# Normalisation statistics and scaling placed per row tile, rotation per half, in a statically scheduled Macaron block

**Trace summary.** The page is one execution under the profiler, slowest core; times in us unless marked ns, Lnnn a source line. Parts: engine busy times, 40 slices in busy tenths (PEclk is TensorE's granted clock), DMA queues, the critical chain, the costliest instruction groups (busy, mean ns, idle before and its releaser), DMA issues.

```text
span 863.6 us, 17536 instructions
## 1 busy us (share of the span) xinstructions
PE 823.4 (95%) x6400; PEld 561.6 (65%) x6400; DVE 614.7 (71%) x1257; ACT 548.5 (64%) x1064; POOL 391.6 (45%) x428
## 2 busy tenths in 40 slices
PE   6999999998999999999999999999999989999996
PEld 5788887776655555655555565555555447987885
DVE  5566568694998898878888878888979604554542
ACT  3666664544657867666867747677667986655642
POOL 2768785547043363360362542331233325665553
PEclk8999999998999999999999999999999999999998
DMA  9800323104584474552454734553551110010001
GB/s 315 309 2 30 113 69 119 39 3 84 155 230 136 96 187 125 163 147 82 108 133 149 186 76 139 115 115 83 164 125 42 41 52 26 25 49 25 25 25 50
DMA packets 65794, 89.78 MB, mean 104 GB/s; under 512 B 19756, under 2 KB 31404, under 8 KB 65452
## 3 DMA queue, kind: packets, MB, share of 16 engines
q1 hardware_dynamic: 65564, 88.57, 37.1%
q10 hardware_dynamic: 144, 0.07, 0.0%
HBM read 45.52 MB, written 40.76 MB: 100 GB/s over the span
## 4 chain that ended last, share of the span: by engine, by line
PE 73%; DVE 13%; ACT 9%; issue 2%; POOL 2%; DMA 1%; SPq 1%; DVEq 0%; POOLq 0%; ACTq 0%
PE psum L872 15%; PE psum L977 13%; PE psum L935 10%; PE psum L841 10%; PE psum L898 9%; PE psum L960 9%; DVE NP L1196 4%; ACT PT L1083 3%; DVE SH L1196 3%; PE psum L851 3%; PE psum L945 2%; PE psum L858 2%; ACT XN L1018 2%; DVE ST L1111 1%; ACT G_f L1037 1%
## 5 line engine op out<-in xcount | busy, mean ns | idle before, releaser
L1083 ACT ACTIVATE PT<-psum 128x512 f32<-128x512 f32 (+2 forms) x640 | 306.7, 585 | 131.4 <-PE psum L960 131.0
L1196 DVE TENSOR_REDUCE NP<-psum 128x1 f32<-128x512 f32 (+2 forms) x448 | 260.3, 643 | 31.1 <-PE psum L945 22.0
L1299 POOL TENSOR_SCALAR_AFFINE_SELECT PT<-PT 128x512 f32<-128x512 f32 x128 | 80.5, 636 | 217.6 <-ACT PT L1083 217.5
L960 PE MATMUL psum<-Q,K 50*128 50x512 f32 (+2 forms) x768 | 147.2, 411 | 10.8 <-ACT PT L1083 7.9
L935 PE MATMUL psum<-K,Q 48*128 48x512 f32 (+2 forms) x768 | 146.8, 408 | 4.2 <-DVE SH L1196 1.3
L872 PE MATMUL psum<-XH,WG_f 128*128 128x512 f32 x352 | 144.3, 410 | 5.2 <-DVE HF_f L1147 3.7
L977 PE MATMUL psum<-PT,V 128*32 128x512 f32 (+3 forms) x1536 | 145.2, 496 | 0.2 <-ACT PT L1083 0.2
L872 PE MATMUL psum<-XL,WG_f 128*128 128x512 f32 x352 | 139.9, 397 | 0.0
L1256 POOL TENSOR_TENSOR HL_f<-HF_f,HH_f 128x512 fp32r<-128x512 f32 x80 | 102.6, 1292 | 72.4 <-ACT HH_f L1047 72.3
L1147 DVE SCALAR_TENSOR_TENSOR HF_f<-psum,US,G_f 128x512 f32<-128x512 f32 x96 | 71.2, 749 | 73.4 <-PE psum L872 32.5
L1196 DVE TENSOR_REDUCE SH<-psum 128x2 f32<-128x256 f32 (+2 forms) x192 | 102.5, 590 | 16.2 <-PE psum L945 15.3
(11 more groups left out here) (78 smaller groups left out, 1106.4 us busy)
## 6 DMA issues: line engine op xcount, KB each, us to landing
zd<-ZH SPq DMA_DIRECT2D x32, 512.0 KB, 4.9
Q<-zd SPq DMA_DIRECT2D x64, 192.0 KB, 4.0
K<-zd SPq DMA_DIRECT2D x64, 192.0 KB, 5.1
zd<-ZL SPq DMA_DIRECT2D x16, 512.0 KB, 4.9
od<-OS SPq DMA_DIRECT2D x32, 256.0 KB, 3.4
OC<-od SPq DMA_DIRECT2D x32, 128.0 KB, 2.7
SC<-rd_ SPq DMA_DIRECT2D x32, 128.0 KB, 2.9
out<-X SPq DMA_DIRECT2D x16, 256.0 KB, 2.1
```

The source lines that it names most:

```text
L960: ins = tn.matmul(dst, K[k][r, p, j * P:(j + 1) * P], Q[k][r, p, 512 * c2 + base:512 * c2 + 512], start=True, stop=True)
L1083: sc.activation(dst, src, ACT.Exp, scale=0.25).then_inc(S["act_exp"], 1)
L1196: ve.tensor_reduce(out=acc, in_=src, axis=AX, op=ALU.max, negate=True).then_inc(S["dve_max"], 1)
L1299: gp_.affine_select(out=pt, in_=pt, compare_op=ALU.is_ge, fill=0.0, base=0, pattern=[[0, 4], [1, P]], channel_multiplier=-1).then_inc(S["p ...
```

**Timings so far.**

| what | value |
| --- | --- |
| median of three runs | 862.66 us |
| the profiled execution | 865.6 us |
| its span in the trace | 863.6 us |
| TensorE busy | 823.4 us (95%), 6400 matmuls |
| VectorE busy | 614.7 us (71%) |
| ScalarE busy | 548.5 us (64%) |
| GpSimd busy | 391.6 us (45%) |
| mean granted TensorE clock | 0.987 |
| chain that ended last, by engine | PE 73%, DVE 13%, ACT 9%, issue 2%, POOL 2% |

**Task.**

```python
def layernorm(x):                      # over the last axis, eps 1e-5
    return (x - mean(x)) / sqrt(var(x) + eps)

def ffn(x):                            # 256 -> 704 -> 256
    g = (x @ gate_w.T) * gate_s
    u = (x @ up_w.T) * up_s
    return ((silu(g) * u) @ down_w.T) * down_s

def attn(x):                           # 16 heads of 16, causal
    q, k, v = heads(x @ Wq.T), heads(x @ Wk.T), heads(x @ Wv.T)
    q = q * cos + rotate_half(q) * sin
    k = k * cos + rotate_half(k) * sin
    att = softmax(q @ k.T / 4 + causal_mask)
    return merge(att @ v) @ Wo.T

x = x + 0.5 * ffn(layernorm(x))
x = x + attn(layernorm(x))
x = x + 0.5 * ffn(layernorm(x))
```

**Modification.** The statistics of a pass become four pieces `dve_bn` and one piece `dve_va` that waits for the four; before, one piece did all. The scaling becomes four pieces `act_xn`, one for each tile. A rotation becomes two pieces `dve_rope`, one for each PSUM bank, and each of the two waits for its own projection and releases its own bank. Each piece has its own wait and signal. The instructions on tiles and their operands are the same in number and form; buffers, places of the stages and all other constants of the timetable are the same. The queues are made anew by the same list schedule from the finer pieces.

```diff
--- before.py
+++ after.py
@@ -81,7 +81,7 @@
            "act_silu": "act_out", "dve_max": "dve_out", "dve_rope": "dve_out", "dve_xl": "dve_out", "dve_h": "dve_out", "dve_t2": "dve_out",
            "dve_xo": "dve_out"}
 
-INNER = {"pool_const": ("pool_ones",), "dve_va": ("dve_bn",), "pool_rs": ("pool_va", "pool_pw"), "dve_nm": ("dve_mn", "dve_nh", "dve_nl"), "pool_r": ("pool_ts", "pool_tc"), "dve_flagint": ("dve_flagsum",)}
+INNER = {"pool_const": ("pool_ones",), "pool_rs": ("pool_va", "pool_pw"), "dve_nm": ("dve_mn", "dve_nh", "dve_nl"), "pool_r": ("pool_ts", "pool_tc"), "dve_flagint": ("dve_flagsum",)}
 
 DMAS = {"dma_ld": 4, "dma_zw": 3, "dma_nm": 2, "dma_oc": 2, "dma_on": 2, "dma_sp": 2, "dma_w2": 2}
 
@@ -376,11 +376,15 @@
         p.ring("ST", 2, (who, c))
         p.ring("XN", 1, (who, c))
         st, xn, x = p.prior["ST", (who, c)], p.prior["XN", (who, c)], p.prior["XA" if (who, c // 2) == ("a", 0) else "X", (who, c)]
-        add(at, 1750, "dve_va", who, c, after=x_ready(who, c) + ([("act_xn",) + st] if st else []))
+        ready = x_ready(who, c)
+        for i in range(4):
+            add(at, 350, "dve_bn", who, c, i, after=[ready[i // 2 if len(ready) > 1 else 0]] + ([("act_xn",) + st + (3,)] if st else []))
+        add(at, 350, "dve_va", who, c, after=[("dve_bn", who, c, i) for i in range(4)])
         add(at, 1400, "pool_rs", who, c, after=[("dve_va", who, c)])
-        add(at + 2, 4 * 491, "act_xn", who, c, after=[("pool_rs", who, c)] + ([("pe_xT",) + xn + (1,)] if xn else []))
+        for i in range(4):
+            add(at + 2, 491, "act_xn", who, c, i, after=[("pool_rs", who, c)] + ([("pe_xT",) + xn + (1,)] if xn else []))
         for kt in range(2):
-            add(at + 4, 400, "pe_xT", who, c, kt, after=[("act_xn", who, c), ("act_id",)] + (x_users(*x) if x else []), room=(1,))
+            add(at + 4, 400, "pe_xT", who, c, kt, after=[("act_xn", who, c, i) for i in range(4)] + [("act_id",)] + (x_users(*x) if x else []), room=(1,))
             add(at + 5, act_ns(512), "act_xh", who, c, kt, after=[("pe_xT", who, c, kt)] + (x_users(*x) if x else []))
             add(at + 5, dve_ns(512), "dve_xl", who, c, kt, after=[("act_xh", who, c, kt)], empties=[("pe_xT", who, c, kt)])
 
@@ -465,8 +469,10 @@
                     add(key(2 * w + ab), act_ns(512), "act_qk", b, cc, w, ab, after=banks_of[ab:ab + 1] + free, empties=banks_of[ab:ab + 1])
                 turned = [("act_qk", b, cc, w, ab) for ab in range(2)]
             else:
-                add(key(2 * w + 1), 4 * dve_ns(512), "dve_rope", b, cc, w, after=banks_of + free + [("dma_cos",), ("dma_sin",)], empties=banks_of)
-                turned = [("dve_rope", b, cc, w)]
+                for ab in range(2):
+                    add(key(2 * w + 1), 2 * dve_ns(512), "dve_rope", b, cc, w, ab, after=banks_of[ab:ab + 1] + free + [("dma_cos",), ("dma_sin",)],
+                        empties=banks_of[ab:ab + 1])
+                turned = [("dve_rope", b, cc, w, ab) for ab in range(2)]
             add(key(2 * w + 1.3), (6 if b in TURN_POOL else 2) * pool_ns(512), "pool_r", b, cc, w, after=turned + [("dma_cos",), ("dma_sin",)])
             add(key(2 * w + 2), act_ns(1024), "act_zh", b, cc, w, after=[("pool_r", b, cc, w)] + ([("dma_zw",) + was] if was else []))
             add(key(2 * w + 2), pool_ns(1024), "pool_zl", b, cc, w, after=[("act_zh", b, cc, w)])
@@ -852,7 +858,8 @@
                 elif kind == "pe_xT":
                     who, c, kt = a
                     e.wait_ge("act_id")
-                    e.wait_ge("act_xn", who, c)
+                    for i in range(4):
+                        e.wait_ge("act_xn", who, c, i)
                     take(piece)
                     for i in range(4):
                         ins = tn.transpose(bank(*piece)[:, i * P:(i + 1) * P], XN[:, i, kt * P:(kt + 1) * P], IDT[:, :])
@@ -1008,16 +1015,14 @@
                     sc.activation(EB[:, :, :], MK[:, 0:256].rearrange("p (a n) -> p a n", a=2), ACT.Copy)
                     sc.activation(MB[:, :], MK[:, 256:448], ACT.Copy).then_inc(S["act_mk"], 1)
                 elif kind == "act_xn":
-                    who, c = a
+                    who, c, i = a
                     k = slot["ST", (who, c)]
                     was = prior["XN", (who, c)]
                     e.wait_ge("pool_rs", who, c)
                     if was:
                         e.wait_ge("pe_xT", *was, 1)
-                    for i in range(4):
-                        ins = sc.activation(XN[:, i, :], X[:, tile_of(who, c, i), :], ACT.Identity,
-                                            bias=NB[k][:, i:i + 1], scale=RS[k][:, i:i + 1])
-                    ins.then_inc(S["act_xn"], 1)
+                    sc.activation(XN[:, i, :], X[:, tile_of(who, c, i), :], ACT.Identity,
+                                  bias=NB[k][:, i:i + 1], scale=RS[k][:, i:i + 1]).then_inc(S["act_xn"], 1)
                 elif kind == "act_xh":
                     who, c, kt = a
                     e.wait_ge("pe_xT", *a)
@@ -1099,18 +1104,20 @@
             ve = nc.vector
             for piece in plan.order["DVE"]:
                 kind, a = piece[0], piece[1:]
-                if kind == "dve_va":
+                if kind == "dve_bn":
+                    who, c, i = a
+                    k = slot["ST", (who, c)]
+                    was = prior["ST", (who, c)]
+                    ready = x_ready(who, c)
+                    e.wait_ge(*ready[i // 2 if len(ready) > 1 else 0])
+                    if was:
+                        e.wait_ge("act_xn", *was, 3)
+                    ve.bn_stats(ST[k][:, i, :], X[:, tile_of(who, c, i), :]).then_inc(S["dve_bn"], 1)
+                elif kind == "dve_va":
                     who, c = a
                     k = slot["ST", a]
-                    was = prior["ST", a]
-                    for ready in x_ready(who, c):
-                        e.wait_ge(*ready)
-                    if was:
-                        e.wait_ge("act_xn", *was)
                     for i in range(4):
-                        ins = ve.bn_stats(ST[k][:, i, :], X[:, tile_of(who, c, i), :])
-                    ins.then_inc(S["dve_bn"], 1)
-                    e.wait_ge("dve_bn", *a)
+                        e.wait_ge("dve_bn", who, c, i)
                     for i in range(4):
                         ins = ve.bn_aggr(MV[k][:, i, :], ST[k][:, i, :])
                     ins.then_inc(S["dve_va"], 1)
@@ -1166,8 +1173,8 @@
                                             bank("pe_dn", ph, c, pr, 0).rearrange("p (a n) -> p a n", a=2), 0.5,
                                             DS[:, :].unsqueeze(1).broadcast_to([P, 2, D]), ALU.mult, ALU.mult).then_inc(S["dve_t2"], 1)
                 elif kind == "dve_rope":
-                    b, cc, w = a
-                    was = prior["T", a]
+                    b, cc, w, ab = a
+                    was = prior["T", (b, cc, w)]
                     n = slice(512 * cc, 512 * cc + 512)
                     e.wait_ge("dma_cos")
                     e.wait_ge("dma_sin")
@@ -1176,12 +1183,10 @@
                         e.wait_ge("pool_zl", *was)
                     else:
                         wait_weights(e)
-                    for ab in range(2):
-                        e.wait_ge("pe_qk", *a, ab)
-                        ps = bank("pe_qk", *a, ab)
-                        ve.tensor_tensor(TR[:, ab, :], ps, COS[:, n], ALU.mult)
-                        ins = ve.tensor_tensor(TR[:, 3 - ab, :], ps, SIN[:, n], ALU.mult)
-                    ins.then_inc(S["dve_rope"], 1)
+                    e.wait_ge("pe_qk", *a)
+                    ps = bank("pe_qk", *a)
+                    ve.tensor_tensor(TR[:, ab, :], ps, COS[:, n], ALU.mult)
+                    ve.tensor_tensor(TR[:, 3 - ab, :], ps, SIN[:, n], ALU.mult).then_inc(S["dve_rope"], 1)
                 elif kind == "dve_max":
                     gr, t, ch, u, hh = a
                     n = s_width(t, ch)
@@ -1258,7 +1263,8 @@
                     ph, c, pr = a
                     t = 4 * c + 2 * pr
                     e.wait_ge("dve_t2", *a)
-                    e.wait_ge("act_xn", f"f{ph}", c)
+                    for i in (2 * pr, 2 * pr + 1):
+                        e.wait_ge("act_xn", f"f{ph}", c, i)
                     gp_.tensor_tensor(X[:, t:t + 2, :], X[:, t:t + 2, :], T2[ph][slot[f"T2f{ph}", a]][:, :].rearrange("p (a n) -> p a n", a=2),
                                       ALU.add).then_inc(S["pool_x"], 1)
                 elif kind == "pool_v1":
@@ -1281,7 +1287,8 @@
                         gp_.tensor_tensor(TR[:, 1, :], TR[:, 1, :], COS[:, n], ALU.mult).then_inc(S["pool_tc"], 1)
                         e.wait_ge("pool_tc", *a)
                     else:
-                        e.wait_ge("dve_rope", *a)
+                        for ab in range(2):
+                            e.wait_ge("dve_rope", *a, ab)
```

**Forecast.** TensorE was taken to bound the kernel. Attention was to give 1.9 us, feed-forward stages and added waits nothing: 862.7 - 1.9 = 860.8 us, range 854.5 to 868 us.

**Effect.** The kernel now needs 1.5% less time.

The changed kernel takes 848.88 us (median of four runs, 847.26 to 849.86) against 862.5 us for the kernel before on the same chip (median of four, 859.47 to 863.26): a ratio of 0.9852, 95% interval 0.9831 to 0.9874. It is faster by 1.5%, 13.6 us, where 1.9 us had been forecast, and lies outside the range given.

The account below looks back on a forecast made before the run.

Parts of the forecast that it names:

- TensorE bounds the kernel: Whole kernel: TensorE is busy 95% of the span; real work replacing fillers or waits can win at most some 9%.
- No instruction on tiles is removed or added: All engines: tile instructions stay the same; a few semaphore waits and signals come in off TensorE, at no priceable cost.
- nothing moves there except by a new order: Feed-forward stages: pieces have low places and run back to back as before, so no gain was counted there.
- 34 us of earlier yielding: Attention: rotation 16.3, statistics 7.4, scaling 10.6 us at most; TensorE lacks work 11%, half the blocks matter: 1.9 us won.
- The new order is the larger uncertainty: All queues: the order made anew from the finer pieces could make the kernel faster or slower; no separate size given.
- The other side: Remade queues end passes later; TensorE waits 1.3 us before transposes four or five times more: 868 us; chance slower 0.35.

Follow-up runs that it names:

- run 19: Not a label: the unchanged kernel before was run 19 times beside the cuts of statistics and scaling; 859.14 us at a mean grant of 0.996, 865.14 us at 0.985.

**Why the prediction was wrong.**

**The main cause of the measured outcome** is the order of the queues that the list schedule makes once statistics and scaling are small pieces. With these two cut and the rotation whole the kernel took 848.26 us against 861.82 us, the whole gain. With all pieces, waits and releases as fine as in the change but the queues in the order of before, it took 865.86 us, none of it. The change itself took 848.88 us against 862.5 us. The new order comes with a new hand-out of PSUM banks, and no run parts the two.

**TensorE bounds the kernel, and time can be won only by giving it real work where it has fillers or waits.** Right for most of the time won. Between the two profiled executions (863.6 and 846.9 us of span) fillers shrank from 67.9 to 61.2 us and idle time from 40.2 to 35.6 us, 11.3 of 16.7 us. The remaining 5.4 us the prediction had no term for: the same real matmuls took less busy time. About 1.4 us of that is the clock, an estimate from the granted clock (TensorE worked for less time at its lower level of 1.2 GHz), and the clock also differs between executions of one kernel; the other 4.0 us are open.

**No instruction on tiles is removed or added, and the few more waits and signals cost nothing that could be priced.** The first half held: counts of VectorE, ScalarE and GpSimd are the same, and the statistics took 411 ns for 410. The second half did not hold for the kernel as a whole: with the fine waits in the old order it was 0.49% slower (0.29 to 0.68%). The signals did not lengthen VectorE's work: four statistics with a signal behind each took 1.40 us, as four with one signal behind the last. The Trainium skill, page "VectorE: DVE Perf Modes", section "The DRAIN you can't avoid", says that a semaphore after each of eight copies costs nothing over one after the last; the 1.40 us agree. But the step behind them came later: the statistics' end started 0.13 us after the last statistic when it waited for four signals, and 0.03 to 0.04 us after it when it waited for one. Over 24 passes that is about 2.4 us on VectorE, an estimate; how much of it reached TensorE is not known.

**In the feed-forward stages the pieces "have low places and run back to back as before, so nothing moves there except by a new order".** This step failed, and it was the one that hid the gain: the sum had a term of nothing there. ScalarE and VectorE are on TensorE's path in a feed-forward step. At one place of the first step, before, a gate's activation stood behind 2.07 us of scaling and the gated product behind 1.40 us of statistics and 0.38 us of their end, and TensorE stood 0.54 us for its bank; after, both go in behind one piece and there is no stop. Over the whole span TensorE's wait for the gated product went from 3.7 us in seven stops to 0.7 us in two. With fine pieces in the old order it stayed at 3.2 us. Up to the first transposed scores the changed kernel needed 5.4 us less (200.4 to 195.0 us), and after the last ones 2.6 us less, together 8.0 of 16.7 us between the two profiled executions. With statistics and scaling cut alone the same two stretches gave 9.2 and 3.8 us, 13.0 of 15.8 us. And the pieces did not all run back to back. Work of another chunk with a still lower place became ready while a whole piece ran, and with small pieces the schedule takes it at the next end of one: other work stands between two scalings of a pass in 24 of 72 places, 19 of them outside the attention stretch. 18 of the 24 passes have their scaling outside it, 13 before (five of these are for attention) and five behind.

**34 us of earlier yielding in attention, TensorE lacking work 11% of the time, an urgent piece behind half of the blocks: 1.9 us.** This term was too small as well. In the attention stretch of the profiled executions fillers and idle time, which the term priced, shrank by 3.8 us, twice the forecast. The stretch as a whole became 8.7 us shorter; the rest, 5.0 us, is in real matmuls that took less busy time, of which about 2.6 us go with the clock (an estimate) and 2.4 us are open. The composition of the 34 us was wrong too. The rotation was nearly half of it (16.3 us), but alone its cut made the kernel slower by 0.41% (864.69 us), and without it the other cuts gave the whole gain (848.26 us). Five of the 16 rotations, and not four, begin before the first transposed scores, and of the six passes in the stretch three are for attention and three for the second feed-forward step. Nor was the gain a sum of single yields: statistics cut alone gave 2.7 us and scaling alone 3.8 us by the medians, neither well clear of nothing, and both 13.6 us. That an engine's mean idle share is no price for an earlier yield, because a block holds up what follows on three engines, is a reading of these numbers and was not measured by itself.

**The new order is the larger uncertainty and "goes either way".** Another draw from the same pieces moved the time by 3 to 4 us: with one constant of the schedule changed, whole pieces took 864.87 us and small ones 851.76 us, where 862.5 and 848.88 us had been measured with the old constant. But the distance between whole and small stayed, 13.1 and 13.6 us. A range of 854.5 to 868 us was wide enough for the scatter of a draw; its middle was wrong, since in both draws the small pieces gave the shorter kernel.

**The other side: other pieces come in between, a pass ends later, TensorE stands before its transposes four or five times more, and the kernel takes 868 us.** It did not happen: TensorE's wait for the scaled rows before its transposes went from 2.5 us in two stops to 3.2 us in two.

**What to carry to other kernels.**

In a kernel whose queues are laid out ahead, a group of small operations on a side engine should not be one piece of the schedule where it may stand ahead of work that TensorE waits for; 2.07 us pieces of scaling and 1.40 us pieces of statistics cut into four gave 1.5%, and only when the order was made anew from them. Finer waits in the old order gave nothing and cost 0.49%. To price such a change, look in each stage at the chain from gate to product to split and ask who stands behind the block, and not only at the busy share of the whole run. Test each kind of piece by itself: cutting the rotation gave nothing in any form tried (864.69 us alone; 848.88 us with it and 848.26 us without it beside the other cuts; 853.6 us with both of its banks held until the end).

**What the runs showed that was not expected.**

TensorE worked at its lower clock in a few short stretches of each execution, and most of them began at a stop or soon after one. At the beginning of attention TensorE stood for 3.11 us before and 2.78 us after (start, duration, idle time in brackets):

```profile
204.93 0.69 PE L960 MATMUL psum<-Q,K 50*128 50x384 f32 x2 [3.11 <-ACT PT L1083]
...
198.52 0.44 PE L967 MATMUL psum<-Q,K 50*128 50x384 f32 x2 [2.78 <-ACT PT L1088]
```

All stretches at the lower level of the kernel before (busy time of each engine, granted clock, DMA share, GB/s):

```profile
15.70:22.60 6.90, 5.96 (x14) 4.79 (x15) 3.22 (x12) 3.65 (x7) 2.27 (x5) 0.51 1.05 376
203.40:210.30 6.90, 5.37 (x20) 3.85 (x20) 0.80 (x2) 4.54 (x10) 4.72 (x4) 0.51 0.98 176
701.70:705.30 3.60, 3.60 (x18) 0.91 (x12) 0.25 (x1) 1.69 (x4) 0.00 (x0) 0.53 0.28 75
851.90:855.40 3.50, 3.50 (x19) 3.50 (x18) 0.00 (x0) 0.00 (x0) 0.00 (x0) 0.51 0.00 0
```

The same of the kernel after:

```profile
15.70:22.60 6.90, 5.10 (x13) 3.98 (x13) 2.27 (x10) 2.53 (x5) 1.66 (x4) 0.51 1.06 378
36.20:39.70 3.50, 3.36 (x10) 2.90 (x11) 1.41 (x3) 1.50 (x3) 2.53 (x5) 0.51 0.71 283
200.00:203.50 3.50, 3.50 (x12) 2.37 (x12) 0.34 (x1) 1.47 (x4) 1.80 (x3) 0.51 1.08 190
834.90:838.40 3.50, 3.50 (x20) 3.50 (x18) 0.00 (x0) 0.00 (x0) 0.00 (x0) 0.51 0.00 0
```

TensorE's busy time in each, times the share of the clock that wasn't granted, is the full-speed work that was lost, an estimate: 9.0 us before and 7.6 us after. At the beginning of attention it is 2.6 us before, nearly as much again as the stop of 3.11 us, and 1.7 us after. The stretch at 701.7 us followed no stop of over 0.55 us in the 10 us before it, the one at 851.9 us a stop of 1.83 us. Everywhere else where TensorE worked the grant was full. The Trainium skill, page "TensorE: Matmul & The Clock Gate", section "What's actually happening", says that the granted rate is half or full (1.2 or 2.4 GHz) and nothing between. The trace agrees: the clock is 0.50 inside such a stretch and 1.00 outside it, and the 0.51 and 0.53 of the rows come from their edges.

The difference of 1.4 us should not be put down to the change. The kernel before, run 19 times beside the cuts of statistics and scaling, had a mean grant of 0.985 to 0.996, and its time went with it: 865.14 us at 0.985, 860.8 to 861.6 us at 0.993 to 0.994, and 859.14 us at 0.996. The four executions of the change were granted 0.985 to 0.989. So a scatter of some 6 us from execution to execution goes with the clock, and the distance of 13.6 us does not: the change was not granted more.

The length that the kernel's own list schedule reaches was a good guide to the chip: 858.9 us for the kernel before (862.5 measured), 844.5 us for the change (848.88), and 857.6 and 857.0 us for statistics and scaling cut alone (858.7 and 857.65). It knew that both cuts together give more than their sum. But it is short by up to 5 us for some and over by 1 us for one (849.2 us, measured 848.26), and it put the rotation's cut at 4.7 us where none was measured.
